# Gathering twelve of the turns of gate and up rows on GpSimd, in one free-running order

### Which function is being tuned?

```python
x = layernorm(x + attn(x))            # x: 2048 tokens x 512; attn: 4 layers of a scanned mixer, width 64
Wg = codebook[idx_gate].reshape(1376, 512)   # codebook 8192 x 8, idx_gate 1376 x 64
Wu = codebook[idx_up].reshape(1376, 512)
Wd = codebook[idx_down].reshape(512, 1376)   # idx_down 512 x 172
g = einsum('bsh,ih->bsi', x, Wg)
u = einsum('bsh,ih->bsi', x, Wu)
x = layernorm(x + einsum('bsi,hi->bsh', silu(g) * u, Wd))
```

### What does the change do?

- Units that take a gathered turn: all ten full up units and the gate units of tiles 0 and 5, twelve instead of seven. What is gathered is now a whole turn (turn 0, sixteen code columns spread over the four groups of partitions), so such a unit has three rounds of four quads instead of four rounds of three. A group of partitions holds eight gathered rows in each of the four column blocks.
- There are 304 quads instead of 324. 28 are done ahead instead of 40 (8 in setup, 20 in the sixteen items: one or two per item instead of two), and a full tile of the feed-forward stage has 28 quads, tile 4 has 24, instead of 28 or 29.
- GpSimd's gathers no longer wait for the quads or in bursts. They are issued in one order (`UP_AFTER` says after how many parts of the down gathers each up gather comes), and wait only for a free buffer: three for down, two instead of one for up.
- The indices of the down gathers lie in a ring of four tiles, refilled by SyncE's queue; those of the up gathers are copied by VectorE out of the indices that it has already (`keep_up`) instead of seven DMAs.
- The shares of `hidden` per slot: 28 or 24 quads over four chunks (7 or 6 a chunk) in even tiles, 5 in odd ones, 7 in the last.

```diff
-    ORDER = [(unit, n, part) for unit in range(2 * TILES) for n in range(ROUNDS) for part in range(parts_in(unit))]
+    TURNS, PARTS = 4, 4
+    BOTH = (0, 5)
+    POOLED = sorted([2 * k + 1 for k in range(FULL)] + [2 * k for k in BOTH])
+    UP_AFTER = (0, 0, 4, 7, 13, 17, 20, 24, 25, 26, 30, 33)
+    def turns_of(unit):
+        return range(1, TURNS) if unit in POOLED else range(TURNS)
+    ORDER = [(unit, turn, part) for unit in range(2 * TILES) for turn in turns_of(unit) for part in range(PARTS)]
...
-    AHEAD_QUADS = EARLY + 2 * ITEMS
+    AHEAD_QUADS = sum(unit < 2 for unit, _, _ in ORDER) + LEAD
...
     def quads_in(t):
-        return range(EARLY + 2 * t, EARLY + 2 * t + 2)
+        slots = AHEAD_QUADS - EARLY
+        return range(EARLY + -(-t * slots // ITEMS), EARLY + -(-(t + 1) * slots // ITEMS))
...
             def gather_up(n):
-                if n == 0:
-                    pool.wait_ge(s["index_up_in"], 16 * len(POOLED))
-                else:
-                    pool.wait_ge(s["summed"], ROUNDS * (list(POOLED)[n - 1] + 1))
+                pool.wait_ge(s["index_up_kept"], 2 if POOLED[n] >= 2 else 1)
+                if n >= UPS:
+                    pool.wait_ge(s["summed"], rounds_through(POOLED[n - UPS]))
+                place = place_of(POOLED[n])
                 for j in range(JD):
-                    if n:
-                        in_step()
-                    elif j and j in BURSTS:
-                        pool.wait_ge(s["up_in"], 16 * j)
...
             def gather_down(k, q):
-                columns = JD if k < FULL else REST // CS
-                begun = q * columns
-                for j in range(columns):
+                if q == 0:
+                    pool.wait_ge(s["index_down_in"], 16 * (1 + max(0, k - IRING + 1)))
                     if k >= RING:
-                        in_step()
-                    elif j in BURSTS and begun + j:
-                        pool.wait_ge(s[f"down_in{k}"], 16 * (begun + j))
+                        pool.wait_ge(s["turned_down"], k - RING + 1)
...
             def turn_up(unit):
...
                 for q in range(KT):
-                    mm(bank[3 + unit % 2][P - SUB:P, q * P:(q + 1) * P], stage_up[:, q * SUB:(q + 1) * SUB], ident[:, :])
+                    for part in range(PARTS):
+                        column = (PARTS * q + part) * CS
+                        mm(bank[3 + unit % 2][part * SUB:part * SUB + CS, q * P:(q + 1) * P], stage_up[n % UPS][:, column:column + CS], ident[:, :],
+                           False, False)
```

More of the change, by code:

```diff
@@ L45, in build, with place_of @@
     UNIT = QUADS // 2
[L46 to L54, removed]
-    ORDER = [(unit, n, part) for unit in range(2 * TILES) for n in range(ROUNDS) for part in range(parts_in(unit))]
+    TURNS, PARTS = 4, 4
+    BOTH = (0, 5)
+    POOLED = sorted([2 * k + 1 for k in range(FULL)] + [2 * k for k in BOTH])
+    UP_AFTER = (0, 0, 4, 7, 13, 17, 20, 24, 25, 26, 30, 33)
+    def place_of(unit):
+        return unit // 2 if unit % 2 else FULL + BOTH.index(unit // 2)
+    def turns_of(unit):
+        return range(1, TURNS) if unit in POOLED else range(TURNS)
+    ORDER = [(unit, turn, part) for unit in range(2 * TILES) for turn in turns_of(unit) for part in range(PARTS)]
     ALL_QUADS = len(ORDER)
@@ L66, in build @@
     WRING = 4
-    OVER = 8
     BCS = 5
     RING = 3
+    UPS = 2
+    LEAD = 4
+    IRING = RING + 1
     SUB = 32
     CHOSEN = 5
-    BURSTS = (0, 6, 11)
-    AT_QUAD, AT_PAIR, AT_SUMS = (1, 2, 2, 3), (2, 2, 2, 3), (3, 2, 3, 3)
-    FIRST_STEP = 13
     EARLY = 8
-    AHEAD_QUADS = EARLY + 2 * ITEMS
-    SHARES = (7, 5)
+    AHEAD_QUADS = sum(unit < 2 for unit, _, _ in ORDER) + LEAD
+    ODD_SHARES = 5
     FIRST_SHARES = 9
@@ L83, in build @@
     TURN_LAST = 20
+    REFILL = 12
     FIRST_DOWN = 13
     def shares_of(k):
-        return FIRST_SHARES if k == 0 else SHARES[0] if k == FULL - 1 else SHARES[k % 2]
+        return FIRST_SHARES if k == 0 else ODD_SHARES if k % 2 and k < FULL - 1 else len(quads_of(k)) // NC
     def chunk_at(k, slot):
@@ L116, in quads_of @@
     def quads_of(k):
[L118 to L135, removed]
+        first, last = (min(ALL_QUADS, sum(unit < 2 * n + 2 for unit, _, _ in ORDER) + LEAD) for n in (k, k + 1))
+        return range(first, last)
     def unit_of(quad):
@@ L140, in round_of, with rounds_through @@
     def round_of(quad):
-        unit, n, _ = ORDER[quad]
-        return ROUNDS * unit + n
+        return quad // PARTS
+    def rounds_through(unit):
+        return sum(len(turns_of(u)) for u in range(unit + 1))
     def ends_round(quad):
-        unit, n, part = ORDER[quad]
-        return part == parts_in(unit) - 1
+        return quad % PARTS == PARTS - 1
     def ends_unit(quad):
-        return 0 <= quad and ends_round(quad) and ORDER[quad][1] == ROUNDS - 1
-    def sums_at(quad):
-        return ends_round(quad - 2)
+        return 0 <= quad and ends_round(quad) and ORDER[quad][1] == TURNS - 1
     def rows_in(unit):
@@ L188, in build @@
         stage_down = [sb(f"stage_down{b}", [P, KT, P]) for b in range(RING)]
-        idx_down = sb("idx_down", [P, KT, INNER // CS], I32)
+        idx_down = sb("idx_down", [P, KT, IRING * JD], I32)
         mv = sb("mv", [P, NT, 2])
@@ L201, in build @@
         w = [sb(f"w{u}", [P, 2, KT, P], F32R) for u in range(WRING)]
-        stage_up = sb("stage_up", [P, P])
+        stage_up = [sb(f"stage_up{b}", [P, P]) for b in range(UPS)]
         idx_up = sb("idx_up", [P, len(POOLED), JD], I32)
@@ L279, in build @@
         sem_names = """consts_made masks_made iotas_made eps_made means_made centre_made
-            first_index_in index_in index_down_in index_up_in idx_cleared first_split idx_split rows_in x_in0 x_in1 x_in2 x_in3 w_in bout_in book_in
+            first_index_in index_in index_down_in index_up_kept idx_cleared first_split idx_split rows_in x_in0 x_in1 x_in2 x_in3 w_in bout_in book_in
             parts_turned parts_kept parts_out0 parts_out1 parts_out2 turned_x x_kept turned_w w_kept rows_turned cols_made sums_made b1_made bout_sum bout_made
@@ L286, in build @@
             bc_in0 bc_in1 bc_in2 bc_in3 bc_in4 one_hot_made candidates chosen_made summed picked_hi picked_lo
-            up_in down_in0 down_in1 down_in2 turned_down w_hi w_lo gate_made up_made gate_silu product act_hi_made act_lo_made
+            up_in0 up_in1 down_in0 down_in1 down_in2 turned_down w_hi w_lo gate_made up_made gate_silu product act_hi_made act_lo_made
             down_made down_added out_normed stored""".split()
@@ L301, in spread_parts @@
             def spread_parts(quad):
-                unit, turn_n, part = ORDER[quad]
-                n, slot = unit // 2, unit % 2 * UNIT + ROUNDS * part + turn_n
+                unit, turn, part = ORDER[quad]
+                n, slot = unit // 2, unit % 2 * UNIT + TURNS * part + turn
                 nw = width(quad)
@@ L317, in parts_out, with refill @@
                     sp.dma_start(whole[:, m, :, :], parts_t[k % 3][:, m, 0:nw]).then_inc(s[f"parts_out{k % 3}"], 16)
+            def refill(k):
+                columns = JD if k < FULL else REST // CS
+                done = k - IRING
+                sp.wait_ge(s[f"down_in{done % RING}"], 16 * KT * JD * (done // RING + 1))
+                sp.wait_ge(s["index_down_in"], 16 * done + 16)
+                place = k % IRING * JD
+                sp.dma_start(idx_down[:, :, place:place + columns], idn[:, :, k * JD:k * JD + columns]).then_inc(s["index_down_in"], 16)
             sp.dma_start(raw[:, 0, 0:JG], ig[0:P, :]).then_inc(s["first_index_in"], 16)
             sp.dma_start(raw[:, 0, JG:JP], iu[0:P, :]).then_inc(s["first_index_in"], 16)
-            sp.dma_start(idx_down[:, :, :], idn).then_inc(s["index_down_in"], 16)
+            sp.dma_start(idx_down[:, :, :], idn[:, :, 0:IRING * JD]).then_inc(s["index_down_in"], 16)
             per_layer = ["L0_attn_ln1_w", "L0_attn_ln1_b", "L0_attn_sc_lin", "L0_attn_ln2_w", "L0_attn_ln2_b", "L0_attn_b2",
@@ L343, in _ @@
             sp.dma_start(raw[0:REST, FULL, JG:JP], iu[last:INNER, :]).then_inc(s["index_in"], 16)
[L344 to L347, removed]
             for quad in range(BCS, EARLY - 1):
@@ L355, in _ @@
             for quad in range(EARLY, ALL_QUADS):
+                for k in range(IRING, TILES):
+                    if quad == quads_of(k - IRING)[REFILL]:
+                        refill(k)
                 spread_parts(quad)
@@ L385, in _ @@
                                pattern=[[HIGH, CS]], channel_multiplier=-1).then_inc(s["masks_made"], 1)
[L386 to L399, removed]
-                    else:
-                        pool.wait_ge(s["candidates"], quad + 1)
-                begun_at[0] = quad
@@ L404, in gather_up @@
             def gather_up(n):
-                if n == 0:
-                    pool.wait_ge(s["index_up_in"], 16 * len(POOLED))
-                else:
```

(87 more changed lines are left out.)

### What does the profiler show before the change?

One profiled execution on the slowest core, in us unless ns is written; L12 is line 12 of the kernel. 1 busy time (PEld: TensorE's weight loads), 2 busy tenths in 40 slices (PEclk: granted clock), 3 DMA queues, 4 the chain that ended last, 5 costly groups with the idle time before them and its releaser, 6 DMA issues.

```text
span 1301.5 us, 16670 instructions
## 1 busy us (share of the span) xinstructions
PE 1241.4 (95%) x5467; PEld 864.9 (66%) x5467; DVE 1052.6 (81%) x2290; ACT 262.4 (20%) x395; POOL 850.0 (65%) x815
## 2 busy tenths in 40 slices
PE   6868999979999999999999999999999999999998
PEld 4534444436777777777777777776777776778876
DVE  3998999868988778878778878777878777879845
ACT  2325676674000000000000000000000000000025
POOL 3566656666677777777766777566777666777700
PEclk8978999989999999999999999999999999999999
DMA  9322222201334323343323433323333323334303
GB/s 216 55 68 52 59 51 52 51 3 36 97 94 93 68 69 87 90 92 83 71 59 84 92 87 83 73 61 76 92 89 84 71 60 78 90 76 87 67 1 130
DMA packets 97291, 98.54 MB, mean 76 GB/s; under 512 B 50797, under 2 KB 55669, under 8 KB 97206
## 3 DMA queue, kind: packets, MB, share of 16 engines
q1 hardware_dynamic: 67572, 89.16, 23.6%
q0 software_dynamic: 25600, 3.33, 7.7%
q10 hardware_dynamic: 4034, 4.98, 1.3%
HBM read 92.50 MB, written 4.90 MB: 75 GB/s over the span
## 4 chain that ended last, share of the span: by engine, by line
PE 87%; DVE 8%; issue 2%; ACT 1%; SPq 1%; DMA 1%; DVEq 0%; ACTq 0%
PE cand L684 46%; PE bank L684 40%; DVE one_hot L1076 3%; DVE work L1060 1%; DMA book_in<-in_L_ffn_codebook 1%; DVE small L1060 1%; DVE chosen L1094 1%; PE cand L860 1%; SPq L325 0%; ACT x L537 0%; PE bank L951 0%; DVE x L1060 0%; DVE tab L1060 0%; ACT x1t_hi L541 0%; DVE work L1321 0%
## 5 line engine op out<-in xcount | busy, mean ns | idle before, releaser
L428 POOL DMA_INDIRECT stage_down<-in_L_ffn_codebook,idx_down x688 | 726.9, 1057 | 335.9 <-issue 185.3
L684 PE MATMUL cand<-one_hot,book 128*128 128x512 f32 (+1 forms) x2592 | 665.7, 399 | 17.1 <-DVE one_hot L1076 17.1
L1076 DVE TENSOR_SCALAR one_hot<-bc,low_of 128x512 fp32r<-128x512 uint16 (+1 forms) x1296 | 545.3, 482 | 116.7 <-PE cand L684 114.6
L684 PEld LDWEIGHTS cand<-one_hot,book 128*128 128x128 f32 x2592 | 477.8, 189 | 206.4 <-issue 61.8
L1094 DVE SCALAR_TENSOR_TENSOR chosen<-bc,high_of,cand 128x512 f32<-128x512 uint16 (+1 forms) x324 | 235.1, 726 | 10.8 <-PE bank L684 7.5
L684 PE MATMUL bank<-x1t_hi,w 128*128 128x512 f32 (+1 forms) x704 | 242.0, 399 | 0.0
L415 POOL DMA_INDIRECT stage_up<-in_L_ffn_codebook,idx_up x112 | 121.0, 1080 | 51.0 <-issue 30.4
L684 PEld LDWEIGHTS bank<-x1t_hi,w 128*128 128x128 f32 (+1 forms) x704 | 130.2, 185 | 33.2 <-issue 2.1
L684 PE MATMUL bank<-x1t_lo,w 128*128 128x512 f32 (+1 forms) x352 | 138.8, 394 | 0.0
L630 ACT ACTIVATE prod<-bank 128x512 f32<-128x512 f32 (+1 forms) x44 | 26.3, 598 | 390.7 <-PE bank L684 390.7
L637 ACT ACTIVATE act_hi<-prod 128x512 fp32r<-128x512 f32 x40 | 25.3, 632 | 335.4 <-DVE prod L1060 335.4
(11 more groups left out here) (179 smaller groups left out, 755.6 us busy)
## 6 DMA issues: line engine op xcount, KB each, us to landing
bc<-index_parts SPq DMA_DIRECT2D x292, 256.0 KB, 3.2
stage_down<-in_L_ffn_codebook,idx_down POOLq DMA_INDIRECT x688, 2.8
bc<-index_parts_rest SPq DMA_DIRECT2D x32, 192.0 KB, 3.2
x<-in_L_attn_x ACTq DMA_DIRECT2D x4, 1024.0 KB, 10.8
out_x<-x SPq DMA_DIRECT2D x16, 256.0 KB, 2.0
stage_up<-in_L_ffn_codebook,idx_up POOLq DMA_INDIRECT x112
index_parts<-parts_t SPq DMA_DIRECT2D x20, 32.0 KB, 1.9
w_in<-in_L_attn_W ACTq DMA_DIRECT2D x2, 256.0 KB, 8.4
```

The source lines that it names most:

```text
L428: pool.indirect_dma_start(stage_down[k % RING][:, q, j * CS:(j + 1) * CS], None, a["L0_ffn_codebook"], bass.IndirectOffsetOnAxis(ap=idx_do ...
L684: return pe.matmul(dst, lhs, rhs, start=start, stop=stop)
L1076: done = v.tensor_scalar(one_hot[quad % 2][:, q, 0:nw], bc[quad % BCS][:, 0:nw], low_of[:, q:q + 1], None, ALU.is_equal)
```

### What were the times without the change?

| what | before |
|---|---|
| time, median of 3 | 1305.3 us (1304.39 to 1306.11) |
| the profiled execution's own time | 1303.51 us |
| its span | 1301.5 us |
| TensorE (PE) busy | 1241.4 us, 95% |
| TensorE weight loads (PEld) busy | 864.9 us, 66% |
| VectorE (DVE) busy | 1052.6 us, 81% |
| ScalarE (ACT) busy | 262.4 us, 20% |
| GpSimd (POOL) busy | 850.0 us, 65% |
| share of the chain that ended last | PE 87%, DVE 8% |

### What did the forecast say?

TensorE was taken to bound the feed-forward stage, with TensorE and VectorE both nearly full in the attention stage. 1305 us less 19 (feed-forward) and 16 (attention) gave 1270 us, range 1258 to 1287.

### What happened to the run time?

New time over old: 0.9694, so faster.

The kernel after took 1265.67 us (median of 4, 1263.85 to 1267.85), the kernel before, run beside it, 1305.7 us: ratio 0.9694, 95% interval 0.9673 to 0.9715, so 40 us or 3.1% faster. The profiled execution has a span of 1262.5 us, 39.0 us less than the span before.

The account below looks back on a forecast made before the run.

Parts of the forecast that it names:

- The feed-forward stage: Feed-forward stage: 8 quads and 9 rounds of sums leave full TensorE, 26 us, less 7 us for turned rows; net 19 us.
- the additional matmuls that put gathered rows in place: Feed-forward stage: sixteen narrow matmuls in each of ten units, mostly overlapping, add 3 to 11 us, middle 7.
- The attention stage: Attention items: 12 quads go, each such item gains 1.2 to 1.5 us before its dependent chain takes over, 16 us in all.
- the chain of variance, root, SiLU, scan and mixing takes over: Attention items: this dependent chain limits the gain to 1.2 to 1.5 us an item, where TensorE would give 2.1 + 0.3.
- The gathers' dates: GpSimd: 880 gathers need about 1,095 us, inside some 1,240 us; every tile's rows are there, the tightest some 20 us early.
- The strongest way to the other side: Middle tiles: gathers 1.7 us apart arrive late, TensorE waits some 10 us in five tiles, about 1320 us; slower given 0.05.
- VectorE does not suffer from free gathers: VectorE beside GpSimd: its time does not seem to suffer from gathers, as 61 in 80 us stood beside a full TensorE.

### Why was the prediction right?

The prediction was 1270 us (1258 to 1287), the measured time 1265.7 us: 35 us forecast, 40 us measured.

**The main cause.** The kernel is faster because TensorE has 20 quads and 12 rounds of sums less: GpSimd gathers that part of the gate and up rows. With five of the twelve gathered turns given back to TensorE (20 quads and five rounds), and everything else of the change in place, the kernel took 1302.8 us against 1265.7. That is 37 of the 40 us. The other seven rounds, which the new layout of a gathered unit saves, stayed away in that run, and together with all the rest of the change they are worth about 3 us. The free issue of the gathers, put alone into the kernel before, left it at 1305.6 us (ratio 1.0, 0.9976 to 1.0023).

**The feed-forward stage: 19 us forecast, 22.4 measured.** The step was 8 quads of 2.08 us and 9 rounds of 1.06 us, 26 us, less 7 us for the additional matmuls that put gathered rows in place. The stretch from the first feed-forward matmul to the last sum fell from 947.3 to 924.8 us. With the 26 us taken as they were, 3.7 us are left for those matmuls: that term was sized too large. The traces show its parts. Sixteen narrow matmuls in four column groups held back the round of sums behind them by 0.87 us, in ten units; I had put 0.9 to 1.7. The four wide ones of a unit before had cost 0.5 us (from the first of them to the candidates behind the sums 1.46 us, where a round of sums alone takes 0.97), in seven units. That makes 5.3 us instead of 7. Where the rest lies is not shown: when eight more quads with two rounds were moved out of this stage, it got shorter by 16.1 us, where the same prices give 18.8.

**The attention stage: 16 us forecast, 17 measured, but not in the way that I described.** The stretch between the first and the last scan fell by 15.0 us, the passage to the feed-forward stage by 4.1 us, and the first scan came 2.1 us later; that this adds up to about my 16 us is partly luck. I had twelve items gain 1.2 to 1.5 us each. But before the change the items had two lengths, measured from one mixing matmul to the next: eight of 8.9 to 9.4 us, with two quads and no round of sums, and seven of 11.2 to 14.0 us, with a round. The shortest items of the kernel after take 8.4 us, so the first kind had about 1 us to give at most. After the change ten take 8.4 to 9.0 us and five 10.1 to 11.2 us, and 155.65 us for the fifteen intervals became 139.77 us. Of these 15.9 us two long items fewer gave 5.9, the shorter mean of the long ones (11.9 to 10.5 us) 7.0, and that of the short ones (9.0 to 8.7 us) 3.0.

That the chain of variance, root, SiLU, scan and mixing takes over was right for the short items. With seven eighths of the candidate matmuls taken out, such items at full clock still took 8.4 us, and the whole stretch got longer (144.5 us against 140.4), since the granted clock fell. The long ones I took as TensorE's alone. With three quarters of the one-hots taken off VectorE in the kernel before, the stretch fell by 9.8 of 155.4 us, so VectorE had its part.

**The passage from attention to feed-forward, 4.1 us, was not in the sum.** Before, TensorE stood 2.34 us in it and then ran a pair of matmuls in 3.59 us at a granted clock of 0.83 (250 to 260 us); after, the same gap was 0.41 us and the pair took 1.96 us. That is 3.6 us of it. Why the gap was longer before was not tried.

**The gathers' dates: this step failed, and the time did not show it.** I reckoned 0.94 + 0.30 us a gather, about 1,095 us for 880 (exactly 1,091), against some 1,240 us until the last rows are due, and the tightest rows some 20 us early. From the first (8.8 us) to the last (1203.6 us) it was 1.36 us a gather: I had taken the shortest instance where the mean was 1.05 us, plus 0.30 us of issue. And TensorE was ready for the last rows at 1205.7 us and not at 1,240, as the forecast saving itself had brought that date forward. The last rows came 0.34 us late; that it was not more was luck. With eight quads moved out of the feed-forward stage, TensorE waited 9.66 us for them and the time stayed at 1266.5 us; with the last 44 gathers also left out the wait was gone (1263.2 us, too near to 1266.5 to price the wait). The strongest way to the other side, gathers late by 10 us in each of five middle tiles, did not come about: TensorE waited for no gather in the middle tiles.

**That VectorE does not suffer from free gathers was right.** The number that I gave for it (GpSimd at work for 61 of 80 us beside a full TensorE) says nothing of VectorE. But its one-hot instruction has a mean of 482 ns before and after, with GpSimd busy 850 us before and 930 us after. The first scan came at 91.9 us before and at 94.0 after; with the free issue alone it came at 95.0, but the profiles of kernels that do not differ there scatter by 3 us (94.2 to 97.2), so this cause is not shown.

### What carries over to other kernels?

Price a unit of work where it is taken from. A quad with its share of the sums was worth 2.0 us in the feed-forward stage, where TensorE is full (16.1 us for eight), and 1.25 us on the average in the attention items (15.0 us for twelve), where the items with two quads took 9.0 us in one half and 11.9 in the other. So measure the periods of a loop one by one before you spread a saving evenly. For an engine that must deliver by a date, use the mean time of its instruction with the issue gap and count up to the last delivery; an engine at 74% busy can have no time left. And when the chain that ended last jumps to another engine, look up how long the main engine waited for it: 0.34 us here means a tie, and the next saving on TensorE (6 us by the last sum of a round, with eight quads moved) went into that wait.

### What did the hardware show that I had not expected?

Taking work off TensorE made the kernel slower. With 20 x 7 matmuls less in the attention stage the granted clock from 120 to 230 us fell from 1.00 to 0.88, that is, TensorE ran part of the time at 1.2 instead of 2.4 GHz, and the whole took 1275.8 us instead of 1265.7. The matmuls left in a chain of dependent steps paid for the lower clock: in one item the mixing pair took 1.78 us, where it takes 1.10 at full clock. The stretch of the scans grew by 4.1 us, and the passage behind it from 40.3 to 44.3 us.
